# A later slot table and a later scatter in the neighbour aggregation of a fused graph and expert layer

## Chip, cores and metric

The kernel runs on one core of a Trainium2 chip. The metric is the device time of one execution, in microseconds (us); the time is given as the median of several executions, and the profile is that of one execution.

## What is computed

The kernel computes two layers over 3327 rows of 256 numbers. Each has an attention or aggregation over a graph and then a mixture of experts. The change touches the second layer's aggregation and the routing behind it. Cut to that:

```python
def _L1_gnn_ref(h, adj, W_neigh, b_neigh, W_self, b_self):
    deg = jnp.sum(adj, axis=1, keepdims=True) + 1e-05
    h_neigh = (adj / deg) @ h
    return relu(h_neigh @ W_neigh.T + b_neigh + h @ W_self.T + b_self)

def _L1_ffn_ref(x, Wg, bg, W1, b1, W2, b2):          # 8 experts, the best 2 for each row
    logits = x @ Wg + bg
    topk_vals, topk_idx = top_k(logits, 2)
    topk_w = softmax(topk_vals)
    ...                                                # silu(a) * g, W2, weighted sum

x = x + _L1_gnn_ref(layernorm(x), adj, ...)
x = x + _L1_ffn_ref(layernorm(x), ...)
```

## The kernel before

The rows are padded to 26 tiles of 128 (T = 26). The program runs in stages: attention, the first experts, and then `aggregation_and_experts`, which this is about. Its first part is the aggregation: for each output tile i, TensorE multiplies 26 blocks of the transposed adjacency with the table `H` held in SBUF, in two float16 terms each, so 52 matmuls a tile (`products`, lines 1531 to 1543). Its second part handles 59 tiles of expert rows that were scattered to a table in HBM, `slot_rows`, sorted by expert.

The aggregation is written out by hand. Every engine has a Python loop `for i in range(0, TOTAL, 2)` that emits the work of a pair of tiles, and `live(i)` says if a tile exists. Work on a pair lags the products: pair j (tiles j and j + 1) goes through these steps.

- `residual` (VectorE) divides by the degree, adds and frees the PSUM accumulator. `products(i)` waits for `residual(i - 2)`, since there are two accumulators.
- `row_norm`, `deviation`, `normalise` make the layer norm. `normalise(j)` writes the rows of pair j into `rows[:, row_slot(j)]`. There are four such places (NROW = 4), so pair j takes the place of pair j - 8, and waits until the four scatters of pair j - 8 have landed:

```python
wait(dve, scattered[row_slot(i)], 64 * (i // 2 // NROW))
```

- `turn_rows` and `route` (TensorE) transpose the rows and multiply them with the gate matrix; `turn_back` (ScalarE) copies between them. `two_best` (VectorE) picks two experts, `count` (TensorE) counts earlier rows of each expert, `write_slots` (VectorE) turns the counts into row numbers.
- `scatter` (GpSimd) issues four indirect DMAs per pair from `rows` into `slot_rows`.

GpSimd also issues the loads of the adjacency tiles into four buffers (NADJ = 4), in the same program order as the scatters. Line 1828 makes the load of tile n wait until tile n - 4 has been multiplied:

```python
wait(pool, acc_ready, i - NADJ + 1 if i >= 2 * NADJ else 0)
```

Beside this, ScalarE and VectorE split the expert weights into two float16 parts (`weight_load`, `weight_hi`, `weight_lo`), at every third tile. After the last pair, SyncE waits for all scatters and for a table of sources, and then loads the first tile of expert rows (lines 1423 to 1431).

Of the kernel before, what the change touches and what calls it, by code (L numbers as in the profile page):

```python
# [17 lines left out]
T = -(-N // P)  # L18
# [621 lines left out]
NCH = NP // CH  # L640
AHEAD = 6
E1 = 8
NADJ, NROW, COUNT_AT, TURN_ROWS_AT, ROUTE_AT = 4, 4, 8, 8, 18
F1 = 512
KF = F1 // P
NS = (2 * NP - E1) // P + E1
# [639 lines left out]
def aggregation_and_experts(nc, t, dram, out):  # L1286


    with ExitStack() as ctx:
# [85 lines left out]
        stage_in, split_hi, split_done = sem("d_stage_in"), sem("d_split_hi"), sem("d_split")  # L1375
        block = ctx.enter_context(nc.Block())
        adjv = dram["adjT"]
        TOTAL = T + 4
        src = dram["slot_rows"].rearrange("(s p) d -> s p d", p=P)
        E_FIRST, E_LAST, E_TOTAL = 6, NS - 3 + (NS - 1) % 2, NS + 4  # L1380
        SPLIT_ORDER = [4, 5, 6, 7, 0, 1, 2, 3]
# [11 lines left out]
        def live(i):  # L1393
            return 0 <= i < T
# [5 lines left out]
        def splits_at(n):  # L1400
            return [n // 3] if n % 3 == 1 and n // 3 < E1 else []
# [128 lines left out]
        def _(pe):  # L1530
            def products(i, first, last):
                u = i % 2
                if first == 0:
                    pe.wait_ge(adj_in[i % NADJ], 16 * (i // NADJ) + 16)
                    wait(pe, out_ready, i - 1)
                for j in range(first, last):
                    left = (t["adj_early"][i] if i < NADJ else adjh[i % NADJ])[:, j * P:(j + 1) * P]
                    nc.tensor.matmul(acc[u][:, 0:D + 1], left, H[:, j, 0:D + 1], start=(j == 0), stop=False,  # L1538
                                     skip_group_check=True)
                    mm = nc.tensor.matmul(acc[u][:, 0:D], left, H[:, j, D + 2:2 * D + 2], start=False, stop=(j == T - 1),  # L1540
                                          skip_group_check=True)
                if last == T:
                    mm.then_inc(acc_ready, 1)
# [19 lines left out]
            def count(i):  # L1563

                pe.wait_ge(chosen_ready, i + 2)
                wait(pe, place_kept, i // 2)
                wait(pe, counts_taken, i // 2)
                pick = chosen[(i // 2) % 2]
                for u in range(2):
                    terms = [(tri, pick[:, u, :]), (ones, running[:, :])] + [(ones, pick[:, 0, :])] * u  # L1570
                    for n, (left, right) in enumerate(terms):
                        mm = nc.tensor.matmul(psC[:, u * E1:(u + 1) * E1], left[:, :], right, start=(n == 0),
                                              stop=(n == len(terms) - 1))
                mm.then_inc(counted, 1)

            pe.wait_ge(ones_set, 3)
            for i in range(0, TOTAL, 2):
                if live(i):
                    products(i, 0, COUNT_AT)
                if live(i - 4):  # L1580
                    count(i - 4)
                if live(i):
                    products(i, COUNT_AT, T)
                    products(i + 1, 0, TURN_ROWS_AT)
                if live(i - 2):
                    turn_rows(i - 2)
                if live(i):
                    products(i + 1, TURN_ROWS_AT, ROUTE_AT)
                if live(i - 2):
                    route(i - 2)  # L1590
                if live(i):
                    products(i + 1, ROUTE_AT, T)
            last = chosen[(T // 2 - 1) % 2]
            pe.wait_ge(logits_taken, T // 2)
            for n, right in enumerate((running[:, :], last[:, 0, :], last[:, 1, :])):
# [48 lines left out]
        def _(dve):  # L1644
# [75 lines left out]
            def write_slots(i):  # L1720
                m = i // 2
                dve.wait_ge(counted, m + 1)
                v.tensor_tensor(place[:, :, :].rearrange("p u e -> p (u e)"), psC[:, 0:2 * E1],
                                region[:, :, :].rearrange("p u e -> p (u e)"), ALU.add).then_inc(place_kept, 1)
                n = 5 * m
                if i < T - 2:
                    n += 1
                    v.tensor_tensor(running[:, :], running[:, :], chosen[m % 2][:, 0, :], ALU.add).then_inc(placed_ready, 1)
                    dve.wait_ge(placed_ready, n)
                    v.tensor_tensor(running[:, :], running[:, :], chosen[m % 2][:, 1, :], ALU.add).then_inc(counts_taken, 1)  # L1730
                dve.wait_ge(place_kept, m + 1)
                for k in range(2):
                    v.tensor_tensor(placed[:, k, :, :], place[:, :, :], one_hot[:, k, i:i + 2, :],
                                    ALU.mult).then_inc(placed_ready, 1)
                dve.wait_ge(placed_ready, n + 2)
                for k in range(2):
                    v.tensor_reduce(slot_f[:, k, i:i + 2], placed[:, k, :, :], AX_X, ALU.add).then_inc(placed_ready, 1)
                dve.wait_ge(placed_ready, n + 4)
                v.tensor_copy(slot_i[:, row_slot(i), :, :], slot_f[:, :, i:i + 2]).then_inc(slots_ready, 1)

            def weight_lo(n):
                e = SPLIT_ORDER[n]
                dve.wait_ge(split_hi, n + 1)
                v.scalar_tensor_tensor(W1[:, e, :, 1, :], stage[:, :, :], w_scale[:, 0:1], W1[:, e, :, 0, :],  # L1744
                                       ALU.mult, ALU.subtract).then_inc(split_done, 1)

            for i in range(0, TOTAL, 2):
                if live(i - 2):
                    residual(i - 1)
                    row_norm(i - 2)  # L1750
                if live(i - 4) and i < T:
                    write_slots(i - 4)
                if live(i - 2):
                    normalise(i - 2)
                if live(i - 4) and i >= T:
                    write_slots(i - 4)
                for n in splits_at(i):
                    weight_lo(n)
                if live(i):
                    residual(i)  # L1760
                if live(i - 2):
                    two_best(i - 2)
                for n in splits_at(i + 1):
                    weight_lo(n)

            def rows_lo(s, u):
                dve.wait_ge(hi_ready, s + 1)
# [56 lines left out]
        @block.gpsimd  # L1824
        def _(pool):
            def load(i):
                if live(i):
                    wait(pool, acc_ready, i - NADJ + 1 if i >= 2 * NADJ else 0)
                    pool.dma_start(adjh[i % NADJ][:, :], adjv[i, :, :]).then_inc(adj_in[i % NADJ], 16)

            def scatter(i):
                m = i // 2
                pool.wait_ge(slots_ready, m + 1)
                pool.wait_ge(token_ready, m + 1)
                pool.wait_ge(copy_ready, i + 2)
                pool.wait_ge(gap_ready, i + 2)
                for k in range(2):
                    for u in range(2):
                        pool.indirect_dma_start(out=dram["slot_rows"], in_=rows[:, row_slot(i), u, k, :], in_offset=None,  # L1839
                                                out_offset=bass.IndirectOffsetOnAxis(ap=slot_i[:, row_slot(i), k, u:u + 1],  # L1840
                                                                                     axis=0)).then_inc(scattered[row_slot(i)], 16)
            for i in range(NADJ, 2 * NADJ):
                load(i)
            for i in range(0, TOTAL, 2):
                for n in (i + NADJ - 1, i + NADJ):
                    if n >= 2 * NADJ:
                        load(n)
                if live(i - 4):
                    scatter(i - 4)
            for q in range(NROW):  # L1850
                pool.wait_ge(scattered[q], 64 * ((T // 2 + NROW - 1 - q) // NROW))

            def store(s, u):
                settled(pool, store_waits, (bw_ready, s + 1), (yw_ready, s + 1))
                nc.gpsimd.tensor_tensor(ys[u][:, :], yw[u][:, :], bw[u][:, :], ALU.add).then_inc(ys_ready, 1)
                settled(pool, store_waits, (ys_ready, s + 1), (place_ready, s + 1))
                if not isinstance(s, int) or s > 0:

                    settled(pool, store_waits, (stored[1 - u], 8 * (s + u)))
                pool.indirect_dma_start(out=out, in_=ys[u][:, :], in_offset=None,  # L1860
                                        out_offset=bass.IndirectOffsetOnAxis(ap=place_i[u][:, 0:1], axis=0),
                                        compute_op=ALU.add).then_inc(stored[u], 16)

            pool.wait_ge(x_stored, 16 * (T // 2))
            steps(pool, store, 2, NS - 1, NS)
            for u in range(2):
                pool.wait_ge(stored[u], 16 * ((NS + 1 - u) // 2))
# [86 lines left out]
```

## Time and profile before

| | us |
|---|---|
| median of 3 runs (1187.79 to 1189.53) | 1189.43 |
| the profiled execution | 1189.43 |
| its span, first to last instruction | 1187.3 |
| TensorE busy | 1046.6 |
| VectorE busy | 785.2 |
| ScalarE busy | 681.4 |
| GpSimd busy | 260.4 |
| aggregation, first to last matmul of its products | 655.5 to about 825.6 |
| first matmul on expert rows | 852.1 |

The profiled execution took 2.1 us more than its span; that part lies outside the first and last instruction. "Busy" leaves out waits and instructions that issue DMAs from ScalarE and SyncE. An engine that is idle costs nothing unless something on the chain that ends last waits for it.

### The profile page before, as it was taken

To read this page: it belongs to the slowest core of one execution; us is meant where nothing else is said; L and a number is where in the kernel's file an instruction comes from. 1 tells how busy PE (TensorE), PEld (TensorE's weight loads), DVE (VectorE), ACT (ScalarE), POOL (GpSimd) and SP (SyncE) were. 2 spreads that over 40 slices of the span, in tenths; PEclk is the share of its full clock that TensorE was granted. 3 is DMA by queue.
4 is the path that set the end of the run, shared out by engine and by line. 5 is a ranking of instruction groups with operands and counts; after the bars stand their busy time and mean duration, and the time that the engine had idled before them with its cause. 6 is when DMAs were issued, how large, how long until landed. Compare 5 with 4: busy or idle time off the path is not lost. (4 is left out here: it accounts for less than half of the span.)

```text
span 1187.3 us, 23865 instructions
## 1 busy us (share of the span) xinstructions
PE 1046.6 (88%) x7666; PEld 828.0 (70%) x7667; DVE 785.2 (66%) x1795; ACT 681.4 (57%) x908; POOL 260.4 (22%) x259
## 2 busy tenths in 40 slices
PE   4768999999999879989897999998399999999992
PEld 3457888888888768878663888887166666666661
DVE  7369999999998365675677466666355545545450
ACT  2659999999998177768653122212145445444441
POOL 1000000000000000006621034443224444444443
PEclk9897999999999969989999999999599999999997
DMA  9927676767760121311040889998523333333332
GB/s 296 289 89 234 216 244 208 243 211 239 226 186 1 42 69 72 107 47 62 1 98 19 209 193 256 231 248 261 220 42 45 52 53 45 52 53 45 52 44 23
DMA packets 72011, 158.09 MB, mean 133 GB/s; under 512 B 7440, under 2 KB 58384, under 8 KB 66192
## 3 DMA queue, kind: packets, MB, share of 16 engines
q1 hardware_dynamic: 48080, 94.18, 25.9%
q0 software_dynamic: 18128, 40.17, 19.3%
q10 hardware_dynamic: 5744, 22.94, 5.3%
q8 instruction: 39, 0.64, 0.2%
q14 instruction: 20, 0.16, 0.0%
HBM read 133.94 MB, written 45.49 MB: 151 GB/s over the span
## 5 line engine op out<-in xcount | busy, mean ns | idle before, releaser
L587 PE MATMUL PS<-G,PT 128*128 128x256 f16 x2028 | 230.4, 273 | 0.0
L587 PEld LDWEIGHTS PS<-G,PT 128*128 128x128 f16 x2028 | 198.9, 98 | 22.9
L1614 PE MATMUL PS<-W,X 128*128 x708 | 164.8, 383 | 8.9 <-DVE X L1770 6.2
L1614 PEld LDWEIGHTS PS<-W,X 128*128 128x128 f16 x708 | 69.4, 98 | 97.0 <-issue 31.2
L1540 PE MATMUL PS<-own_H,adj_room 128*128 128x256 f16 x572 | 129.3, 273 | 0.0
L1538 PE MATMUL PS<-own_H,adj_room 128*128 128x257 f16 x572 | 129.3, 273 | 0.0
L1634 PE MATMUL PS<-adj_room,X 128*128 x472 | 111.6, 380 | 0.2 <-issue 0.2
L1860 POOL DMA_INDIRECT out_dram<-X,place_i x59 | 91.9, 1558 | 88.0 <-DVE place_i L1784 79.8
L574 PE MATMUL PS<-ident,probs 128*128 128x128 f32 x676 | 90.0, 280 | 22.3 <-DVE PT L435 20.5
L435 DVE SCALAR_TENSOR_TENSOR PT<-PS,PT 128x1024 f16<-128x1024 f32 x104 | 103.4, 1016 | 4.4 <-ACT PT L284 4.4
L574 PEld LDWEIGHTS PS<-ident,probs 128*128 128x128 f32 x676 | 76.3, 144 | 31.9 <-issue 23.9
L429 DVE SCALAR_TENSOR_TENSOR probs<-score,probs 128x3327 f32<-128x3327 f32 x26 | 94.1, 3621 | 3.5 <-ACT score L302 3.4
L405 DVE CUSTOM_DVE_ANT_0 score<-S2row,maskbias 128x3327 f32<-128x3327 f32 x26 | 93.8, 3606 | 2.3 <-issue 2.3
L284 ACT ACTIVATE PT<-PS 128x1024 f16<-128x1024 f32 x104 | 84.3, 866 | 14.3 <-PE PS L574 13.7
L1634 PEld LDWEIGHTS PS<-adj_room,X 128*128 128x128 f32 x472 | 85.1, 190 | 9.7 <-issue 0.4
L1477 ACT ACTIVATE X<-PS 128x256 f16<-128x256 f32 x59 | 22.7, 384 | 119.1 <-PE PS L1603 119.1
L1788 DVE SCALAR_TENSOR_TENSOR own_H<-PS,w_unscale,own_H 128x1024 f32<-128x1024 f32 x59 | 75.7, 1284 | 22.4 <-PE PS L1614 16.8
L1067 DVE SCALAR_TENSOR_TENSOR c_G_lo<-c_G,c_g_scale,c_G_hi 128x512 f16<-128x512 f32 x52 | 41.3, 794 | 62.6 <-ACT c_G_hi L984 62.4
L771 POOL MEMSET c_unit<- 128x128 f32 x1 | 0.2, 205 | 375.2 <-POOLq L70 375.2
L297 ACT ACTIVATE probs<-score,straight 128x3327 f32<-128x3327 f32 x26 | 80.3, 3087 | 0.9 <-DVE sloped L423 0.9
L291 ACT ACTIVATE maskbias<-adjf,big 128x3327 bf16<-128x3327 f32 x26 | 80.3, 3087 | 0.0
L302 ACT ACTIVATE score<-score,sloped 128x3327 f32<-128x3327 f32 x26 | 79.9, 3072 | 0.0
(272 smaller groups left out, 1894.2 us busy)
## 6 DMA issues: line engine op xcount, KB each, us to landing
adjf<-adj_dram SPq DMA_DIRECT2D x26, 1664.0 KB, 8.0
slot_rows<-blank SPq DMA_DIRECT2D x26, 1032.0 KB, 11.1
adj_room<-adjT_dram POOLq DMA_DIRECT2D x22, 832.0 KB, 10.2
W<-eW_dram ACTq DMA_DIRECT2D x8, 1024.0 KB, 5.0
adj_room<-eW_dram ACTq DMA_DIRECT2D x8, 1024.0 KB, 10.2
X<-slot_rows SPq DMA_DIRECT2D x59, 129.0 KB, 3.3
own_H<-eb_dram SPq DMA_DIRECT2D x8, 512.0 KB, 5.3
adj_room<-eW_dram ACTq DMA_DIRECT2D x8, 512.0 KB, 8.3
```

The source lines that it names most:

```text
L284: nc.scalar.activation(PThi[u][:, a * P:b * P], psT[g % 2][:, 0:(b - a) * P], ACT.Copy, scale=P_SCALE).then_inc(hi_ready, 1)
L291: nc.scalar.activation(bias[u][:, 0:N], adjf[u][:, 0:N], ACT.Relu, bias=big[:, :], scale=-EDGE_SCALE).then_inc(mask_ready, 1)
L405: v.tensor_tensor_reduce(score[u][:, 0:N], S2row[:, 0:N], bias[u][:, 0:N], 1.0, -2 * FAR, ALU.subtract, ALU.max, rowmax[u][:, :]).then_inc ...
L429: v.scalar_tensor_tensor(probs[u][:, 0:N], score[u][:, 0:N], 1.0, probs[u][:, 0:N], ALU.mult, ALU.max, accum_out=total[u][:, :]).then_inc( ...
L435: v.scalar_tensor_tensor(PTlo[u][:, a * P:b * P], psT[g % 2][:, 0:(b - a) * P], P_SCALE, PThi[u][:, a * P:b * P], ALU.mult, ALU.subtract). ...
L574: mm = nc.tensor.transpose(psT[g % 2][:, (j - a) * P:(j - a + 1) * P], probs[u][:, j * P:(j + 1) * P], ident[:, :])
L587: mm = nc.tensor.matmul(acc[u][:, 0:D], left, right, start=(j == 0 and n == 0), stop=(j == T - 1 and n == 2))
L1538: nc.tensor.matmul(acc[u][:, 0:D + 1], left, H[:, j, 0:D + 1], start=(j == 0), stop=False, skip_group_check=True)
L1540: mm = nc.tensor.matmul(acc[u][:, 0:D], left, H[:, j, D + 2:2 * D + 2], start=False, stop=(j == T - 1), skip_group_check=True)
L1614: mm = nc.tensor.matmul(psHE[u][:, n * F1:(n + 1) * F1], left[u][:, k, :], W1[:, e, k, part, n * F1:(n + 1) * F1], start=(m == 0), stop=(m ...
L1634: mm = nc.tensor.matmul(psY[u][:, 0:D], actT[u][:, k, :], W2[:, e, k, :], start=(k == 0), stop=(k == KF - 1))
L1860: pool.indirect_dma_start(out=out, in_=ys[u][:, :], in_offset=None, out_offset=bass.IndirectOffsetOnAxis(ap=place_i[u][:, 0:1], axis=0), c ...
```

## The change

`count` moves from the eighth block of the first tile to the end of the pair's work, and `route` from block 18 to the end of the second tile. `two_best` of a pair moves into the next step of VectorE's loop, ahead of `normalise`, and `write_slots` moves one step later. The scatter moves one step later too. GpSimd's loads are written for tiles i + 7 and i + 8 in step i, where they were for i + 3 and i + 4; tile 7's load moves from ahead of the loop into its first step. The loop gets one more step.

```diff
-NADJ, NROW, COUNT_AT, TURN_ROWS_AT, ROUTE_AT = 4, 4, 8, 8, 18
+NADJ, NROW, TURN_ROWS_AT = 4, 4, 8
...
-        TOTAL = T + 4
+        TOTAL = T + 6
...
             for i in range(0, TOTAL, 2):
                 if live(i):
-                    products(i, 0, COUNT_AT)
-                if live(i - 4):
-                    count(i - 4)
+                    products(i, 0, T)
                 if live(i):
-                    products(i, COUNT_AT, T)
                     products(i + 1, 0, TURN_ROWS_AT)
                 if live(i - 2):
                     turn_rows(i - 2)
                 if live(i):
-                    products(i + 1, TURN_ROWS_AT, ROUTE_AT)
+                    products(i + 1, TURN_ROWS_AT, T)
                 if live(i - 2):
                     route(i - 2)
-                if live(i):
-                    products(i + 1, ROUTE_AT, T)
+                if live(i - 4):
+                    count(i - 4)
...
                 if live(i - 2):
                     residual(i - 1)
                     row_norm(i - 2)
-                if live(i - 4) and i < T:
-                    write_slots(i - 4)
+                if live(i - 4):
+                    two_best(i - 4)
                 if live(i - 2):
                     normalise(i - 2)
-                if live(i - 4) and i >= T:
-                    write_slots(i - 4)
-                for n in splits_at(i):
-                    weight_lo(n)
+                for e in splits_at(i):
+                    weight_lo(e)
                 if live(i):
                     residual(i)
-                if live(i - 2):
-                    two_best(i - 2)
-                for n in splits_at(i + 1):
-                    weight_lo(n)
+                if live(i - 6):
+                    write_slots(i - 6)
+                for e in splits_at(i + 1):
+                    weight_lo(e)
...
-            for i in range(NADJ, 2 * NADJ):
+            for i in range(NADJ, 2 * NADJ - 1):
                 load(i)
             for i in range(0, TOTAL, 2):
-                for n in (i + NADJ - 1, i + NADJ):
-                    if n >= 2 * NADJ:
-                        load(n)
-                if live(i - 4):
-                    scatter(i - 4)
+                load(i + 2 * NADJ - 1)
+                load(i + 2 * NADJ)
+                if live(i - 6):
+                    scatter(i - 6)
```

## Rows read from the trace of the kernel before

**Rows 1.** The page's first line.
```profile
span 1187.3 us, 23865 instructions
```

**Rows 2.** Chain that ended last, 700 to 850 us: start, us, what.
```profile
701.73 0.44 PE PS L1550 x4
...
714.70 0.44 PE PS L1550 x4
```

**Rows 3.** Waits, 655 to 850 us: total us, times, longest us.
```profile
POOL adj_room L1829 <- PE PS L1540: 81.0, 18, 28.6
...
PEld PS L1559 <- ACT hT_r L1453: 4.0, 4, 1.1
```

**Rows 4.** Timeline of GpSimd: start, us, line, operation [idle before].
```profile
700.25 0.56 POOL L1829 DMA_DIRECT2D adj_room<-adjT_dram  x1 [5.34 <-PE PS L1540]
701.12 1.15 POOL L1839 DMA_INDIRECT slot_rows<-rows,slot_i  x1 [0.30 <-issue]
...
705.16 0.97 POOL L1839 DMA_INDIRECT slot_rows<-rows,slot_i  x1 [0.30 <-issue]
...
728.37 2.43 POOL L1839 DMA_INDIRECT slot_rows<-rows,slot_i  x1 [0.30 <-issue]
```

**Rows 5.** Timeline of TensorE, 701 to 702 us.
```profile
701.46 0.27 PE L1540 MATMUL PS<-own_H,adj_room 128*128 128x256 f16 x1
701.57 0.60 PE L1550 MATMUL PS<-ident,rows 128*128 128x128 f32 x4
```

**Rows 6.** Line 1839, the four scatters issued from 700 to 706 us.
```profile
DMA to landing us min/median/max: 6.3/6.7/7.0
```

**Rows 7.** Line 1839, the four scatters issued from 753 to 759 us.
```profile
DMA to landing us min/median/max: 8.4/9.0/9.4
```

**Rows 8.** Line 1839, the four scatters issued from 816 to 823 us.
```profile
DMA to landing us min/median/max: 3.4/3.8/5.9
```

**Rows 9.** Line 1829, the load issued at 700.25 us.
```profile
DMA to landing us min/median/max: 10.1/10.1/10.1
```

**Rows 10.** Timeline around the last pairs, 823 to 843 us.
```profile
823.84 0.17 DVE L1696 TENSOR_TENSOR logits<-PS,bg 128x16 f32<-128x16 f32 x1 [3.85 <-PE PS L1559]
...
826.35 0.17 DVE L1717 TENSOR_TENSOR chosen<-one_hot 128x16 f16<-128x16 f32 x1
...
829.27 0.73 DVE L1680 TENSOR_SCALAR rows<-X,moments,rstd 128x256 f32<-128x256 f32 x2
...
829.99 0.17 DVE L1723 TENSOR_TENSOR place<-PS,region 128x16 f32<-128x16 f32 x1
830.06 1.12 PE L1550 MATMUL PS<-ident,rows 128*128 128x128 f32 x4 [3.20 <-DVE rows L1680]
...
830.91 0.17 DVE L1739 CAST slot_i<-slot_f 128x4 int32<-128x4 f32 x1
...
833.77 0.17 DVE L1696 TENSOR_TENSOR logits<-PS,bg 128x16 f32<-128x16 f32 x1 [2.68 <-PE PS L1559]
...
838.07 1.08 POOL L1839 DMA_INDIRECT slot_rows<-rows,slot_i  x1 [1.91 <-DVE slot_i L1739]
```

**Rows 11.** Chain that ended last, 838 to 850 us.
```profile
842.41 4.55 DMA slot_rows<-rows,slot_i
...
847.10 0.47 SPq L1428
```

**Rows 12.** Windows: stretch, length, busy by engine, then PEclk, DMA share, GB/s.
```profile
826.00:827.00 1.00, 0.28 (x5) 0.19 (x5) 0.90 (x8) 0.00 (x0) 0.00 (x0) 1.00 1.03 418
828.00:829.00 1.00, 0.00 (x0) 0.00 (x0) 0.71 (x4) 0.26 (x1) 0.00 (x0) 0.84 0.74 289
...
852.00:853.00 1.00, 0.94 (x3) 0.47 (x4) 0.00 (x0) 0.00 (x0) 0.00 (x0) 0.50 0.15 26
...
856.00:857.00 1.00, 0.96 (x6) 0.40 (x4) 0.10 (x1) 0.01 (x1) 0.00 (x0) 1.00 0.00 0
```

**Rows 13.** Windows of 4 us near the start, same columns.
```profile
96.00:100.00 4.00, 3.50 (x17) 3.47 (x18) 4.00 (x4) 3.57 (x2) 0.00 (x0) 0.50 0.83 236
100.00:104.00 4.00, 4.00 (x31) 3.35 (x30) 3.04 (x9) 3.81 (x2) 0.00 (x0) 0.80 0.94 272
```

## The prediction, made before the changed kernel was run

> **What bounds the kernel now.** I first took the span from the page [rows 1] and then looked only at the aggregation, since no other stage is touched. The chain that ended last shows what sets its pace: the transposes of one pair start at 701.73 and those of the next at 714.70, 12.97 us apart [rows 2]. The timeline of TensorE has one product matmul every 0.11 us there [rows 5], and a pair has 104 of them: 11.5 us of the 12.97. The rest is transposes, gating and counting. So TensorE is the bound, and it hardly ever waits: the list of waits has 4.0 us in 4 waits ahead of `route` (line 1559, for ScalarE's `turn_back`) [rows 3]. Three of these lie in steps 4, 10 and 16, where ScalarE's copy stands behind a weight split; the fourth is after the last product. GpSimd is far from busy, but its program is one queue: it stood 81.0 us ahead of the loads of line 1829, each until TensorE had finished a tile [rows 3]. Whatever stands behind such a load waits with it.
>
> **The change, part by part.**
>
> *TensorE: `route` and `count` later.* No instruction is added or removed. In steps 4, 10 and 16 `route` gets 8 more blocks of cover (16 matmuls x 0.11 = 1.8 us), against a wait of about 1.0. That removes 3 x 0.97 = 2.9 us. `count` waits for `chosen` and for the previous `write_slots`; VectorE has both behind it by the end of a pair. Nothing added.
>
> *VectorE: `two_best` before `normalise`.* `two_best` spans 823.84 to 826.52, 2.7 us; `write_slots`, which leaves that place, 829.99 to 831.08, 1.1 us [rows 10]. The rows of a pair are ready 1.6 us later. TensorE wants them only in the middle of a 13 us step, after `route`, one whole tile (5.8 us) and 8 blocks, and the work that VectorE has between is about 7 us. Covered in the middle, not at the tail.
>
> *GpSimd: where the scatter stands among the loads.* This is the step that decides. The loads keep their order and conditions: tile n still waits for tile n - 4. What changes is what stands behind them. Before, step i issued load(i + 4), which waits for tile i, and then scatter(i - 4). Now step i issues load(i + 8), which waits for tile i + 4, and then scatter(i - 6). Put by pair: the scatter of pair j - 8 was behind tile j - 4. It now comes in step j - 2, behind load(j + 6), so behind the end of products(j + 2). `normalise(j)`, which reuses the place of pair j - 8, waits for exactly this scatter, and TensorE wants its rows 8 blocks after products(j + 2). Four row places covered the scatter by some six tiles; now the cover is 8 blocks.
>
> The price of one such pair follows from the pair at 700 us, with the same instructions in the same order. The load is issued at 700.25, the fourth scatter at 705.16 [rows 4], and there the transposes start at 701.57 without a wait [rows 5]. In the new order the rows would be written only when the last scatter has landed. The landing took 6.3 to 7.0 us here [rows 6], 8.4 to 9.4 with the DMA queues fuller [rows 7], 3.4 to 5.9 with no load in front [rows 8]. I take 6.5, near the pair that has the load in front, a little less since the same bytes will be spread over a longer time. Then: 705.16 + 6.5 = 711.66, + 0.12 for the wait to end, + 0.73 for the two row writes, + 0.06 to TensorE [rows 10] = 712.57. The stall is 712.57 - 701.57 = 11.0 us. Bounds: with the median of 3.8 it is 8.3. With the 753 us group, last landing 8.4 after an issue 4.83 behind its load, it is 12.8.
>
> A rule of the Trainium skill speaks of this landing: by "DMA: Bandwidth & Descriptors", section "Queues, rings and completion order", a completion's increment lands only after every earlier write from the same DMA engine. By it the scatters would not end before the 832 KB load ahead of them. The trace does not show that: the load issued at 700.25 landed after 10.1 us, at 710.35 [rows 9], and the first scatter, issued at 701.12, landed by 708.1 at the latest [rows 4, 6]. By the rule the lower bound would be a landing at 10.1 behind the load's issue and a stall of 9.7 instead of 8.3; the row decides, and the lower bound stays.
>
> Who has it: pairs j = 8, 10, ..., 18, six pairs, each with both loads live. For all six TensorE, VectorE and ScalarE wait together; nothing runs ahead, as the next product's accumulator needs the `residual` behind the waiting `normalise`. 6 x 11.0 = 66.0.
>
> Pair 20 is milder: load 26 does not exist, so scatter(12) stands behind load(25) and the end of tile 21. From that load's issue to the transposes it is again 12.3 us; TensorE has `route` and `count` (1.1), a tile (5.8) and its 8 blocks (1.3 after the load's issue) = 8.2. 4.1 us. Pairs 22 and 24: no load in front, covered.
>
> One scatter in about 13 takes 2.43 instead of 1.0 us to issue [rows 4]; it was so in 4 of 13 pairs. Two in the waiting pairs: 2 x 1.4 = 2.8 us.
>
> *The clock.* After the last dense products (825.6) the granted clock is 1.00 at 826, 0.84 at 828 to 829 [rows 12] and then 0.50: it falls about 3 us into a gap. Dense matmuls begin again at 852.06, and the clock is 1.00 from 856 [rows 12]: some 3.9 us at 1.2 instead of 2.4 GHz, a loss of 2.0 us. A gap of 11 us is over three times as long as the fall took, so each of the six pairs pays it: 6 x 2.0 = 12.0. Low bound 0. High bound: after the gap that ended at 96.5 the clock was at half for all of 96 to 100 and 1.6 us of the next 4 [rows 13], 5.1 us, a loss of 2.6.
>
> *The tail.* After the last product, VectorE now starts `residual(25)` at 825.6 rather than 826.4 (no `two_best` before it), but has `two_best(22)`, 2.7 us, ahead of `normalise(24)`, in which the 0.36 us wait for the deviation goes under: rows start at 830.8 instead of 829.27. The way on to the logits is 4.5 us as before (829.27 to 833.77 [rows 10]): 835.3. `two_best(24)` ends at 838.0, `write_slots(22)` at 839.1. Only then may scatter(22) begin; before, it was over by 836.2. So eight indirect DMAs are left in a row, 1.27 us apart (0.97 + 0.30 [rows 4]): the last is issued at 839.3 + 7 x 1.27 = 848.2 instead of 842.41 [rows 11]. SyncE waits for it. +5.8 us.
>
> *Sum.* 66.0 + 4.1 + 2.8 + 12.0 + 5.8 - 2.9 = 87.8 us. The profiled execution took 1189.43 us, which is also the median of the runs shown: 1277 us.
>
> **Rivals.**
>
> *The main case*, stalls with the clock falling: 1277, own range 1262 to 1290. For it: the order of waits in the program, which leaves no other way for the scatter. 0.60.
>
> *Quick landing or a clock that stays up.* Stalls of 8.3 and no clock loss: 49.8 + 1.4 (pair 20) + 5.8 - 2.9 = 54, 1243 us; with one of both in part, up to 1262. For it: DMA traffic per time halves. Against: two loads are in flight just when the scatters are. 0.16.
>
> *Crowded landing.* 6 x (12.8 + 2.6) = 92.4, + 5.9 (pair 20) + 4.2 (slow issues) + 5.8 - 2.9 = 105.4, so 1295 us, beyond 1290. For it: the weight loads of ScalarE fall into the same wait; rows 7 are such a time. 0.20.
>
> *No stall: the moved scatter is early enough.* Then only the tail and the removed waits are left: +2.9, 1192.3 us, slower by 0.24%; if VectorE's part of the tail is all that counts (+1.5), 1188.0, no change. 0.03 for both, a third of it within 0.2%.
>
> *The other side: faster.* The place is `route` in steps 4, 10 and 16; the price -2.9 us, 1186.5 us, 0.24% faster. It decides only if stalls and tail together cost under 0.5 us, that is if the last scatter lands before the eighth block and GpSimd's eight last scatters are hidden behind the source table, which was ready near 842.4. Against: the fourth scatter is issued 3.6 us after the eighth block even without its landing. 0.01.
>
> **How the numbers follow.** About 0.2% (2.4 us) is what this kernel's measurement can tell from no change. Slower holds 0.60 + 0.16 + 0.20 + 0.02 = 0.98, same 0.01, faster 0.01. The range 1245 to 1299 takes in all but the ends of both landing cases.
>
> **What would show it.** In the profile after: GpSimd's scatter of pair j - 8 right behind a load that waited for line 1540; VectorE waiting at line 1680 for the DMA of `slot_rows`, 7 times, six near 10 us; TensorE waiting at line 1550 for `rows`, about 70 us in all; the granted clock at 0.5 in part of every step from 10 to 20, steps of about 26 us instead of 13; the wait ahead of line 1559 gone in step 4; and the first expert matmul some 88 us later, near 940. It would be wrong if TensorE reached line 1550 with no wait, if the steps 10 to 20 kept 13 us, or if the scatters landed far from 6.5 us.

## The result, and the profile after

The changed kernel takes 1268.24 us (median of 4 runs, 1265.93 to 1269.19) against 1189.48 us before (4 runs, 1187.79 to 1190.42): the ratio is 1.0661, with a 95% interval from 1.0642 to 1.0679. The forecast was 1277 us. The profiled execution took 1268.58 us, its span is 1266.4 us, 79.1 us longer than that of [rows 1].

The list of waits of the changed kernel, 655 to 935 us (total, times, longest), answers to [rows 3].

```profile
POOL adj_room L1824 <- PE PS L1540: 171.9, 18, 30.1
...
DVE rows L1677 <- DMA slot_rows<-rows,slot_i: 79.9, 7, 13.6
...
PE PS L1550 <- DVE rows L1677: 65.7, 8, 10.8
...
PE PS L1559 <- ACT hT_r L1453: 0.7, 1, 0.7
```

VectorE waits 79.9 us at the row write (line 1677 now, 1680 before), in 7 pairs, for scatters to land; none of this was there before. TensorE waits 65.7 us in front of the transposes: 56.4 us in the six full pairs, 4.4 in pair 20, and 4.9 after the last product, where the kernel before waited 3.2. The waits for ScalarE's copy ahead of `route` are gone but for the one after the last product.

One stall, on the chain that ended last of the changed kernel, with the rows that answer to [rows 2, 4]: GpSimd waits for the tile and issues the load (first line, from the timeline), then the four scatters; the fourth lands; the rows are written; TensorE transposes. The chain's short pieces between two issues, of 0.30 us, are left out.

```profile
724.04 0.53 POOL L1824 DMA_DIRECT2D adj_room<-adjT_dram  x1 [6.21 <-PE PS L1540]
```

```profile
724.99 1.04 POOL slot_rows L1834
726.32 1.00 POOL slot_rows L1834
727.63 0.97 POOL slot_rows L1834
728.91 4.56 DMA slot_rows<-rows,slot_i
733.56 0.75 DVE rows L1677 x2
734.35 1.12 PE PS L1550 x4
...
753.29 4.53 DMA slot_rows<-rows,slot_i
757.92 0.75 DVE rows L1677 x2
758.71 1.12 PE PS L1550 x4
...
777.42 6.62 DMA slot_rows<-rows,slot_i
784.13 0.74 DVE rows L1677 x2
784.92 1.11 PE PS L1550 x4
```

From one transposes to the next it is 24.36 us (758.71 - 734.35) and 26.21 us, where [rows 2] have 12.97. The last landing, counted from the start of its issue, took 4.56, 4.53 and 6.62 us; in the other three full pairs 4.82, 4.51 and 6.19.

The windows of the changed kernel over that first stall (length, busy of PE, PEld, DVE, ACT, POOL, then PEclk, DMA share, GB/s) answer to [rows 12].

```profile
724.00:726.00 2.00, 1.52 (x14) 1.09 (x12) 0.00 (x0) 0.00 (x0) 1.54 (x2) 1.00 0.78 118
...
728.00:730.00 2.00, 0.00 (x0) 0.00 (x0) 0.00 (x0) 0.00 (x0) 1.57 (x2) 0.82 1.10 193
730.00:732.00 2.00, 0.00 (x0) 0.00 (x0) 0.00 (x0) 0.00 (x0) 0.00 (x0) 0.50 0.76 267
732.00:734.00 2.00, 0.00 (x0) 0.00 (x0) 0.44 (x2) 0.00 (x0) 0.00 (x0) 0.50 0.04 14
...
736.00:738.00 2.00, 2.00 (x11) 1.42 (x10) 1.02 (x1) 0.95 (x1) 0.00 (x0) 0.50 0.00 0
738.00:740.00 2.00, 2.00 (x14) 1.46 (x12) 1.93 (x4) 0.21 (x1) 0.00 (x0) 0.62 0.00 0
740.00:742.00 2.00, 2.00 (x21) 1.85 (x19) 1.79 (x13) 0.38 (x1) 0.22 (x1) 1.00 0.84 250
```

Two things are to be seen. The granted clock falls during the gap and is at half until about 739.5, five microseconds after the work began again; TensorE is busy for all of 736 to 738 with only 11 matmuls in the window, and has 21 in 740 to 742. And the DMA queues run dry in the stall (share 0.04 in 732 to 734): with TensorE waiting, no tile comes free and no new load is issued.

The tail of the changed kernel, again from the chain, answers to [rows 11].

```profile
914.20 0.97 POOL slot_rows L1834
...
923.22 2.62 DMA slot_rows<-rows,slot_i
925.97 0.47 SPq L1428
```

Eight scatters stand in a row from 914.20. The last is issued 22.4 us after the last `residual` starts (900.79) and was issued 16.0 us after it before (826.44 to 842.41), but it landed in 2.62 us instead of 4.55.

Where the time came from, from transposes to transposes of both traces: steps before the first reuse of a row place (1.1 us less, of it 0.96 the removed wait in step 4), six full stalls 57.4, half-rate clock behind them 15.2, the stall of pair 20 4.6, the clock behind that 2.9, the tail 3.0, and the removed waits in steps 10 and 16 -1.9. Together 80.1, with 80.0 measured between the transposes of step 2 and the first expert matmul (257.42 against 177.38 us). A stall is counted here by what it adds to a step, 0.16 us more than the idle time in the list of waits. The rest of the span is 1 us shorter than before, ahead of step 2.

### The profile page after: what moved, and what is told of

Read it like the earlier page. It is cut to its first block and busy times, and to the rows that moved or that the text cites. A ratio compares the mean times of both kernels' runs of the same rounds, so it can differ in the third digit from the quotient of the medians.

```text
span 1266.4 us, 23865 instructions
## 1 busy us (share of the span) xinstructions
PE 1064.9 (84%) x7666; PEld 837.6 (66%) x7667; DVE 784.9 (62%) x1795; ACT 681.5 (54%) x908; POOL 253.1 (20%) x259
## 5 line engine op out<-in xcount | busy, mean ns | idle before, releaser
L587 PEld LDWEIGHTS PS<-G,PT 128*128 128x128 f16 x2028 | 198.4, 98 | 22.4
L1538 PE MATMUL PS<-own_H,adj_room 128*128 128x257 f16 x572 | 143.0, 292 | 0.0
L1540 PE MATMUL PS<-own_H,adj_room 128*128 128x256 f16 x572 | 142.2, 290 | 0.0
L284 ACT ACTIVATE PT<-PS 128x1024 f16<-128x1024 f32 x104 | 84.3, 865 | 13.7 <-PE PS L574 13.2
L817 PE MATMUL c_psH<-W 128*128 128x256 f16 x624 | 80.4, 282 | 0.0
```

The source lines that it names most:

```text
L284: nc.scalar.activation(PThi[u][:, a * P:b * P], psT[g % 2][:, 0:(b - a) * P], ACT.Copy, scale=P_SCALE).then_inc(hi_ready, 1)
L587: mm = nc.tensor.matmul(acc[u][:, 0:D], left, right, start=(j == 0 and n == 0), stop=(j == T - 1 and n == 2))
L817: mm = nc.tensor.matmul(psH[b % 2][:, (m % 2) * CH:(m % 2 + 1) * CH], w1p[left][:, k, m * P:(m + 1) * P], HT[right][:, k, c * CH:(c + 1) * ...
```

## Experiments

Each group of runs had the kernel before on the same chip; ratios are to that, with the 95% interval in brackets. The edits are to the changed kernel, if nothing else is said.

**1. The loads back in their place.**

```diff
-            for i in range(NADJ, 2 * NADJ - 1):
+            for i in range(NADJ, 2 * NADJ):
                 load(i)
...
-                load(i + 2 * NADJ - 1)
-                load(i + 2 * NADJ)
+                for n in (i + NADJ - 1, i + NADJ):
+                    if n >= 2 * NADJ:
+                        load(n)
```

> The changed kernel, but GpSimd's loads stand where they stood before (tiles i + 3 and i + 4 in step i); everything else of the change stays. Theory (the scatter stands behind a load that waits for the tile just multiplied): no wait of VectorE for a scatter in steps 10 to 22, steps of 13 us, the clock at 1.0; what is left is the removed waits (-3.0 us) and the longer tail (+3.0 us): 1189.5 us, 1188 to 1191. Rival (the later route, count and two_best cost the time): near 1268 us.

Measured: 1189.05 us, ratio 0.9998 (0.9988 to 1.0007). The list of waits of this run, 655 to 850 us:

```profile
POOL adj_room L1824 <- PE PS L1540: 54.5, 7, 30.1
POOL slot_rows L1834 <- DVE slot_i L1736: 45.7, 12, 11.4
```

There is no wait for a scatter at line 1677 any more, and the scatters now wait only for their slots. The steps from 4 to 22 are 12.97 us, all of them. The tail kept its cost: from the transposes of step 24 to the first expert matmul 34.7 us against 31.9, +2.8, which the removed waits (-3.0) pay for. So the later `route`, `count`, `two_best`, `write_slots` and the later scatter together cost nothing on balance, and the whole +79 us hangs on where the scatters stand among GpSimd's loads.

**2. The loads alone.** The kernel before, with the two edits of GpSimd's loads as in the change, and the scatter left at i - 4.

```diff
-                for n in (i + NADJ - 1, i + NADJ):
-                    if n >= 2 * NADJ:
-                        load(n)
+                load(i + 2 * NADJ - 1)
+                load(i + 2 * NADJ)
                 if live(i - 4):
                     scatter(i - 4)
```

> The kernel before, with only GpSimd's loads moved to tiles i + 7 and i + 8 in step i; the scatter keeps its step. Theory: the scatter of pair j - 8 then stands behind the end of tile j, two tiles earlier than in the changed kernel, so it lands before the rows are wanted: 1189.5 us, 1188 to 1191; the stall needs both moves. Rival (the loads' place alone does it): most of the +79 us, above 1240 us.

Measured: 1198.39 us, ratio 1.0084 (1.0067 to 1.0101), 7 us above the expected band. The rival's 1240 is far off, yet "no stall" was wrong too. The waits of this run, 655 to 865 us:

```profile
PE PS L1559 <- ACT hT_r L1453: 7.1, 5, 3.0
DVE rows L1680 <- DMA slot_rows<-rows,slot_i: 7.1, 3, 2.8
```

VectorE waits three times for a scatter, up to 2.8 us. TensorE's transposes still come in time, but the weight split, which stands behind the row write on ScalarE and VectorE, ends late, and `turn_back` with it: steps 10 and 16 take 15.8 and 17.9 us (13.9 before), step 22 14.9. In step 16 TensorE waits 3.0 us for the copy, and behind that wait the clock is at half (granted 0.50 in 776 to 778), some 1.6 us of the 17.9. A wait too short to reach TensorE through the rows reached it through the copy.

**3. A fifth row place.** The changed kernel with NROW = 5. Five small tables of the expert part and `kept` move to free words of a large buffer to make room.

```diff
-NADJ, NROW, TURN_ROWS_AT = 4, 4, 8
+NADJ, NROW, TURN_ROWS_AT = 4, 5, 8
...
-        tile_f, expert_f, shift, source_f = (sb(n, [P, NS]) for n in ("tile_f", "expert_f", "shift", "source_f"))
+        tile_f = sb("tile_f", [P, NS])
+        spot = free + NS * E1
+        expert_f, shift, source_f, balance, weight = (tables[:, spot + n * NS:spot + (n + 1) * NS] for n in range(5))
...
-        kept, balance, weight = sb("kept", [P, NS, 2]), sb("balance", [P, NS]), sb("weight", [P, NS])
+        kept = tables[:, spot + 5 * NS:spot + 7 * NS].rearrange("p (s k) -> p s k", s=NS)
```

> The changed kernel with five row places in place of four (some small tables of the expert part move to free SBUF). Theory: pair j then reuses the place of pair j - 10, whose scatter stands behind the end of tile j, so no stall although GpSimd's order is the slow one: 1189.5 us, 1188 to 1192. Rival (late scatters crowd the DMA queues or hold GpSimd and the loads): stays above 1230 us.

Measured: 1191.70 us, ratio 1.0018 (1.0008 to 1.0027). GpSimd's order is the slow one here, and the scatters stand behind the same loads as in the changed kernel. VectorE still waits for them six times, 10.1 us in all and 2.6 at most, but TensorE's stalls are gone, but for two steps that are 0.8 us longer. So a late scatter alone costs 1.5 us. The rest of its cost comes from the row place being wanted again. The 2 us over the kernel before are these two and the tail, less the removed waits.

**4. One tile earlier.**

```diff
-            for i in range(NADJ, 2 * NADJ - 1):
+            for i in range(NADJ, 2 * NADJ - 2):
...
-                load(i + 2 * NADJ - 1)
-                load(i + 2 * NADJ)
+                load(i + 2 * NADJ - 2)
+                load(i + 2 * NADJ - 1)
```

> The changed kernel with loads i + 6 and i + 7 in step i, so that the scatter stands behind the end of one tile earlier. Theory: 10.3 us from load issue to transposes against 8.1 us of cover (route and count 1.0, a tile 5.8, 1.3 of the 8 blocks): a stall of 2.2 us in each of 7 pairs, too short for the clock to fall: about 1205 us, 1199 to 1215. Rival (all or nothing, with the clock falling in each pair): above 1225 us; no stall at all: below 1193 us.

Measured: 1244.04 us, ratio 1.0461 (1.0444 to 1.0479): far outside the expected band, on the rival's side. The waits, 655 to 912 us, and a stall on the chain of this run:

```profile
PE PS L1550 <- DVE rows L1677: 45.0, 8, 7.1
```

```profile
740.32 1.02 POOL slot_rows L1834
...
744.22 7.82 DMA slot_rows<-rows,slot_i
752.14 0.74 DVE rows L1677 x2
752.93 1.12 PE PS L1550 x4
```

The cover was as worked out: the load was issued at 739.46 and TensorE's gap begins at 747.67, 8.2 us later. But the rows came 13.5 us after the load, not 10.3. The last landing took 7.8 us, and 7.8 to 9.5 in the six full pairs, mean 8.5, where the changed kernel has 4.5 to 6.6. Here TensorE runs on while the scatters are in flight, and the next load (746.19) is issued behind them. The average stall of the seven is 5.7 us, not 2.2, and the clock fell behind every one of them. The expectation missed in the landing; what a stall of 2.2 us would have done to the clock, this run does not show.

**5. The clock kept up.** The changed kernel with fillers on TensorE in front of the waiting transposes; they write an unused bank.

```diff
+                for _ in range({10: 76, 12: 76, 14: 76, 16: 76, 18: 76, 20: 76, 22: 36}.get(i, 0)):
+                    nc.tensor.matmul(PS[:, 5, 0:D], ones[:, :], H[:, 0, 0:D], start=True, stop=True)
                 if live(i - 2):
                     turn_rows(i - 2)
```

> The changed kernel with filler matmuls on TensorE ahead of the waiting transposes: 76 in each of steps 10 to 20 (76 x 0.11 = 8.4 us, a little less than the waits there), 36 in step 22, into an unused PSUM bank; they add nothing to the output. Theory (each stall costs its own length and then a stretch at 1.2 GHz, together 18 us over seven steps): the stalls stay, the clock stays at 1.0 in these steps, about 1250 us, 1247 to 1254. Rival (the half clock hides under other waits and costs nothing of its own): 1268 us. If the fillers delayed the rows: above 1268 us.

Measured: 1256.62 us, ratio 1.0591 (1.0564 to 1.0617). That is above the expected 1247 to 1254 and below the rival's 1268. Against the 1.0654 to 1.0661 of the changed kernel it is 7.5 to 8.3 us less, not 18, with an interval of some 3 us to each side; in the traces, from the transposes of step 2 to the first expert matmul, 11.3 us less (246.1 against 257.4). Two windows of both runs, the changed kernel first:

```profile
740.00:780.00 40.00, 25.43 (x216) 21.45 (x213) 15.52 (x74) 4.17 (x7) 10.21 (x12) 0.84 0.74 167
780.00:820.00 40.00, 26.07 (x196) 21.46 (x197) 15.24 (x67) 5.09 (x9) 5.69 (x7) 0.74 0.46 105
```

```profile
740.00:780.00 40.00, 38.28 (x352) 33.71 (x351) 18.16 (x77) 4.38 (x7) 10.21 (x12) 0.99 0.70 163
780.00:820.00 40.00, 37.23 (x342) 32.48 (x340) 16.94 (x79) 5.09 (x9) 5.94 (x8) 1.00 0.56 130
```

VectorE's wait for the scatters stayed (78.7 us in 7 pairs), and from 740.5 the clock stayed up until after the last product. It was at half once, from 737.1 to 740.5, behind the 2.1 us that TensorE still waited in step 10 when its fillers were done; that cost 1.7 us. So the clock loss is real and comes from the gap. Taking it away gave back less than the 18 us: beside these 1.7 us, at full speed a wait of 1.4 us for ScalarE's copy and one of 1.3 ahead of `count` come out, which the slow matmuls had covered, and the stalls were some 0.3 us longer each in this run.

**6. The transposes later.** `TURN_ROWS_AT` 16 in place of 8.

```diff
-NADJ, NROW, TURN_ROWS_AT = 4, 4, 8
+NADJ, NROW, TURN_ROWS_AT = 4, 4, 16
```

> The changed kernel with the transposes of the rows after block 16 of the second tile, not 8. Theory (the stall is the time from the load's issue to the written rows less the blocks that TensorE has before them): 8 blocks more, 1.8 us, in each of 7 pairs, less up to 1 us where the gating then waits for ScalarE: 1256 us, 1253 to 1260. Rival (the step's length is set elsewhere, by VectorE or the loads): 1268 us.

Measured: 1258.55 us, ratio 1.0607 (1.0586 to 1.0628). That is 6 us less than the changed kernel by the ratios, and 10.0 us by the traces (from the transposes of step 2 to the first expert matmul 247.4 against 257.4). TensorE's gaps in the full pairs are 7.0 to 8.1 us, where they were 8.7 to 10.8, and waits of 1.0 and 0.7 us appear ahead of `route`. The direction and the size per gap (1.3 to 2.2 us, and one of 3.5) agree with "landing less cover": the seven gaps are 14 us shorter together. Some 4 us of that came back. `count` waited 1.5 us in step 22, and the clock fell twice more than in the changed kernel, at 742.5 behind the 1.0 us wait ahead of `route` and at 879.0 behind the wait of `count`, for 3.4 us each. The forecast was 12 us less; that the 1258.55 us lie in the expected 1253 to 1260 is in part the faster chip (1186.65 us for the kernel before).

**7. The later gating alone.** The kernel before, with `route` five blocks later where ScalarE is late.

```diff
+                route_at = 23 if i in (4, 10, 16) else ROUTE_AT
...
-                    products(i + 1, TURN_ROWS_AT, ROUTE_AT)
+                    products(i + 1, TURN_ROWS_AT, route_at)
...
-                    products(i + 1, ROUTE_AT, T)
+                    products(i + 1, route_at, T)
```

> The kernel before, with the gating matmuls five blocks later (after block 23, not 18) in steps 4, 10 and 16 alone. Theory (the three waits of 0.97 us for ScalarE are the whole gain in the change, and no tail is lost): 1186.6 us, ratio 0.9976. Rival (the waits come back as a later two_best, count or residual): 1189.5 us, ratio 1.000.

Measured: 1184.74 us against 1186.65 us of this chip, ratio 0.9988 (0.9976 to 1.0001). The interval holds both the theory's 0.9976 and the rival's 1.000; the traces decide. The three steps took 13.44 us instead of 13.93: half of the removed wait came back at once as a wait of `count` for `two_best`, which now began later.

**8. The next loads held back.** The kernel of run 4, in which GpSimd also waits for the scatters.

```diff
+                if live(i - 8) and live(i + 2 * NADJ - 2):
+                    pool.wait_ge(scattered[row_slot(i - 8)], 64 * ((i - 8) // (2 * NROW) + 1))
                 load(i + 2 * NADJ - 2)
                 load(i + 2 * NADJ - 1)
```

> The kernel of the one-tile run (1244 us), in which GpSimd also waits, ahead of the next pair of loads, until the scatter just issued has landed. In that run the next load was issued right behind the scatter and the last landing took about 8 us; in the changed kernel, where the stall itself holds the next load back, it took 4.5 to 6.6. Theory (the load behind it lengthens the scatter): landing near 5 us, stalls of 2 to 3 us in place of 5.7, mostly too short for the clock to fall: 1200 to 1218 us. Rival (the landing's length has another cause, such as the load in front or the weight loads): 1240 to 1246 us.

Measured: 1235.27 us, ratio 1.0388 (1.0370 to 1.0406), between the two and nearer to the rival. The stalls are 3.0 to 5.0 us, mean 4.2, and the clock fell behind all seven. From the chain of this run:

```profile
723.72 5.39 DMA slot_rows<-rows,slot_i
729.39 0.69 POOL adj_room L1824
...
742.67 7.31 DMA slot_rows<-rows,slot_i
750.27 0.69 POOL adj_room L1824
...
763.36 6.79 DMA slot_rows<-rows,slot_i
...
783.66 5.71 DMA slot_rows<-rows,slot_i
```

In the six full pairs the last landing took 5.4 to 7.6 us, mean 6.7, against 8.5 in run 4 and 5.2 in the changed kernel: the load behind the scatters is part of the cause, somewhat more than half of the difference. The traces point to ScalarE's weight load for the rest. In this run it was in flight beside four of the six (7.31, 6.79, 7.56, 7.30 us) and not beside the other two (5.39 and 5.71). Run 4 has 7.82, 8.75, 8.73 and 9.50 us with it, 7.86 and 8.14 without; in the changed kernel the two long landings (6.62 and 6.19) are in steps whose weight load was issued about 1 us ahead of the first of the two tile loads (764.77 and 765.92 us, 840.06 and 841.12). No run took the weight loads away, and the held load now overlaps the one after it, so this part is not shown.

**9. The changed kernel again,** on the chip of runs 8 and 10.

> The changed kernel once more, on the same chip as this group, as the base of the comparisons: ratio 1.066 to the kernel before.

Measured: 1267.66 us against 1188.99 us, ratio 1.0654 (1.0633 to 1.0676). The second trace splits a little differently and adds up to the same: six full stalls 60.6 us (last landings 4.84, 7.09, 6.40, 4.88, 5.39 and 5.84, mean 5.7), half-rate clock behind them 13.7, pair 20 4.3 and 1.5, tail 2.8; 257.3 us from the transposes of step 2 to the first expert matmul.

**10. A version that beats both.** The kernel before, with run 7's edit and these.

```diff
-NADJ, NROW, COUNT_AT, TURN_ROWS_AT, ROUTE_AT = 4, 4, 8, 8, 18
+NADJ, NROW, COUNT_AT, TURN_ROWS_AT, ROUTE_AT = 4, 4, 12, 8, 18
...
+                route_at = {4: 23, 10: 23, 16: 23, 24: 14}.get(i, ROUTE_AT)
```

> The kernel before with the gating after block 23 in steps 4, 10 and 16, after block 14 in step 24, and count after block 12 of the first tile in place of 8. The run with the later gating alone gave back 0.47 us of each 0.97 us, as count then waited. Theory (the waits are local and no chain is behind them): steps of 12.97 us throughout, -2.9 us, and -0.8 us where two_best no longer holds up the last residual: ratio 0.9969. Rival (VectorE's residual moves back instead): ratio 0.9988 as before.

Measured: 1186.19 us against 1188.99 us, ratio 0.9973 (0.9963 to 0.9983): faster than the kernel before, by 2.8 us or 0.27%. All steps up to 24 take 12.96 us now. The 0.8 us at the end did not stay: the transposes of step 26 came 9.08 us after those of step 24 (9.88 before), but from there to the first expert matmul it was 22.9 us (22.0 before), of which the last scatter's landing took 5.41 us instead of the 4.55 of [rows 11].

## Why the prediction was right, and where its sizes were off

*The bound and the place.* Right. TensorE's step is the measure, and the step that decided was GpSimd's: the scatter of pair j - 8 stood behind a load that waits for tile j + 2. Runs 1 and 3 show it from both sides, by taking away the order and by taking away the early reuse. That pairs 8 to 18 pay in full, pair 20 less and 22 and 24 nothing came out as forecast: 7 waits. VectorE's are longer than the forecast "near 10 us" (11.2 to 13.6 in the full pairs), as VectorE stands ready before TensorE runs out of blocks.

*The six stalls: 66.0 forecast, 57.4 measured.* The term that was mis-sized is the landing, 6.5 us taken for the last scatter and 5.2 measured as a mean (5.7 in the trace of run 9, whose stalls are 60.6). I took it from pairs before the change that had the same load in front, and made it only a little shorter. In those pairs the next load came 2.1 us after the issue of the fourth scatter (705.16 in [rows 4]):

```profile
707.29 0.58 POOL L1829 DMA_DIRECT2D adj_room<-adjT_dram  x1 [1.16 <-PE PS L1540]
```

In the stall it doesn't come, as the windows show. Run 8 against run 4 bears out that the load behind matters, for somewhat more than half. The other instructions of the sum (issues, end of the wait, row writes) were right to 0.1 us.

*The clock: 12.0 forecast, 15.2 measured*, 2.2 to 3.0 us for each gap and not 2.0: the half rate lasted about 5 us of work, like the longer of the two cases in [rows 12, 13]. The second trace has 13.7. Run 5 adds that keeping the clock up gave back less, 7 to 11 us of 18 with the clock loss of pair 20 in it, in part since slow matmuls cover waits on ScalarE and VectorE.

*Pair 20: 4.1 forecast, 4.6 measured*, but I gave it no clock loss, and it had one, 2.9 us. Run 4's gaps of some 5 us and run 8's first of 3.0 us had it too. Gaps far shorter than 11 us were enough.

*Slow issues: 2.8 forecast, none came.* No scatter of the changed kernel took more than 1.12 us to issue. The step that failed is taking the long issues as a share of all scatters. They go with VectorE's weight split (`weight_lo`, 2.35 us), which the kernel before has here:

```profile
727.58 2.35 DVE L1744 SCALAR_TENSOR_TENSOR W<-adj_room,w_scale,W 128x2048 f16<-128x2048 f32 x1 [2.60 <-ACT W L1464]
```

The scatter that starts at 728.37 [rows 4], inside it, ends at 730.80, 0.9 us after the split. The four long issues of the kernel before (2.33 to 2.48 us) all start inside such a split, and so do those of runs 1, 2, 3, 7 and 10, 23 in all (1.9 to 2.9 us each); no scatter that starts outside one took more than 1.4 us. In the changed kernel and in runs 4, 5, 6, 8 and 9 no scatter meets a split. No run moved a split alone to test it.

*The tail: 5.8 forecast, 3.0 measured.* The last issue was as late as worked out, relative to the last product; its landing took 2.62 us and not 4.55 (2.43 in run 9), and `route` of the pair before had moved behind the last product, which ended that product 0.8 us earlier.

*The removed waits: -2.9 forecast, -2.9 measured* (steps 4, 10 and 16); those of steps 10 and 16 lie inside the stalled steps of the changed kernel. Run 1 shows the steps clean.

*The sum: 87.8 forecast, 79 to 80 measured.* The stalls, the slow issues and the tail were taken 14 us too high, the clock and pair 20 some 7 us too low. That the total missed by only 8 us is in part luck.

The rival of a quick landing was partly true: the landing was shorter than I took it, but the clock did fall. The crowded landing is not this kernel's; run 4 has it. The rule of the Trainium skill weighed there ("DMA: Bandwidth & Descriptors", "Queues, rings and completion order": the increment lands behind every earlier write of its DMA engine) would have put the first scatter behind the load. In the changed kernel the load issued at 724.04 landed after 7.8 us, at 731.84, and the first scatter, issued at 724.99, after 6.5 us, at 731.5. In the third stall it is 782.4 for the load (772.65 and 9.8) and 780.7 for the first scatter (773.52 and 7.2). Again the trace does not show the rule. My expectation for run 4 is the real miss of the study: it worked with 10.3 us from the load to the transposes, a time from a case in which the stall itself kept the queues empty, and 13.5 came.

## What to carry to other kernels

When a queue holds two kinds of work in program order, ask of each instruction which wait stands in front of it, and count the distance to its consumer in the consumer's own time; a buffer rotation that was ample can go to nothing by moving a load some tiles ahead. A landing time belongs to the traffic in which it was taken: here the stall lightened it, and a shorter stall made it longer (5.2 us and 8.5). And a gap of some microseconds on TensorE cost here its length plus the half-rate work after it, of which part was cover for others. The version that came out faster than the kernel before (run 10) moved `route` and `count` by a few blocks and left GpSimd's order alone.

## What the runs showed of the hardware

TensorE's granted clock can fall from 2.4 to 1.2 GHz behind quite short gaps, and does not always. All twelve traces have a wait of 2.75 us ahead of the first product of the aggregation. Behind it the clock was at half in nine of them and stayed at 1.00 in three (the kernel before, run 2 and run 9). Run 9 is the changed kernel again, and runs 7 and 10 are the kernel before with small edits and do have the fall, so it has nothing to do with the change. In the trace of the changed kernel:

```profile
654.00:656.00 2.00, 2.00 (x12) 1.44 (x11) 0.00 (x0) 0.00 (x0) 1.06 (x3) 0.55 0.81 289
656.00:658.00 2.00, 2.00 (x13) 1.48 (x11) 0.00 (x0) 0.00 (x0) 0.00 (x0) 0.60 1.09 364
658.00:660.00 2.00, 2.00 (x20) 1.75 (x19) 0.00 (x0) 1.36 (x1) 0.00 (x0) 1.00 1.04 230
```

It cost 1.6 us there (20.8 us from the first product to the first transposes, 19.2 in the kernel before). In run 5 the clock fell behind a gap of 2.1 us in step 10 and stayed up behind one of 2.1 us in step 20; in run 6 it fell at 742.5 us behind a wait of 1.0 us.

The landing of a scatter of the same size, issued in the same way, ranged from 2.4 to 10.4 us over these runs. The shortest are the last ones of the tail, with no tile load in flight; the longest are those of run 4, with a tile load in front, one behind and a weight load beside them.

A scatter whose issue began while VectorE's 2.35 us weight split ran took 1.9 to 2.9 us on GpSimd instead of about 1.0, in 23 of 23 cases.
